# Squaring and applying key matrices on four quadrants of the array, in one kernel of an audio tower

## The chip, the cores and the metric

One core of a Trainium2 chip runs the whole program in one launch. The metric is the device time of that program in microseconds; a change is compared by the median of several runs on the same chip. All data are 32-bit floats.

## The reference

A batch of 64 signals of 20,000 samples is cut into frames of 256 samples at a hop of 128 and turned by a windowed cosine transform into 158 frames of 128 numbers, `h`. Each frame is one "chain" of 64 rows (the signals are the time axis of what follows). Then

```
n  = layernorm(h);  m = layernorm(n) * gamma + beta
q, k, v, rk, rv, b, rb = split(m @ W_slow.T)      # 8 heads of 64; q, k, rk softmaxed, b, rb through a sigmoid
for t in 64 steps:   W += b_t (v_t - W k_t) k_t^T ;          z_t = W q_t        # fast weights, linear
for t in 64 steps:   R += rb_t (rv_t - R rk_t) rk_t^T ;      h_t = z_t + R softmax(h_{t-1})
h = h + n + h_t @ W_out.T
h = h + ffn(layernorm(h))                         # 2 shared experts, 8 routed ones of which the 2 best count, gelu
```

The first loop is linear. Its updates `U = b (V - A U)`, with `A` strictly lower triangular and made of the grams of the keys, are found without a loop: `(I + L)^-1 = (I - L)(I + L^2)(I + L^4)...(I + L^32)` is applied to the scaled values. The updates of the second loop come from the same kind of solve with `rk`; only its `softmax(h)` needs the 64 steps in order.

## The kernel before

**Tiles.** Two chains make one tile of 128 partitions: chain 0 in partitions 0 to 63, chain 1 in 64 to 127. There are 80 tiles. `tiles_and_recurrence` does for each tile the transform (`frame_products`), two layer norms, the projections (`project_bkq`, `project_rk_v`, `project_rv`), the softmaxes, the transposition of the keys (`turn_keys`), the grams (`strict_grams`, `causal_grams`), the solve, the read-out `z` and the states of `R` at steps 32, 40, 48 and 56 (`make_levels`). These go to DRAM. Sixteen tiles (32 chains of 8 heads, 256 small recurrences) make a group, which the code and the prediction call a pair, for its two halves; a group's recurrence (class `Recurrence`) runs its 64 steps beside the sixteen tiles after it, on VectorE, ScalarE and GpSimd, in two halves `g` of 128 recurrences, one on each partition. It begins by loading what the sixteen tiles have stored (`load_pair`). The last recurrence runs beside `feed_forward`, which follows the tiles with its own program.

**The solve.** Two systems (first loop, second loop) of 8 heads are held in four units `u` of four heads: units 0 and 1 are the heads 0 to 3 and 4 to 7 of the first system, 2 and 3 those of the second. `PQ[u]` keeps a power `PW` and its transpose `Q`, 64x64 for each head and chain. `turn_first` makes the first transposes. A round (`round_`, levels 0 to 2) calls `product` for each unit: 8 products add `Q @ X` to X in the PSUM bank `xps`, 16 square `PW` and `Q` into one of three banks, `ring`. Every product is 64x64x64: the rows of a chain (`w in CHAINS`) go to the same rows of the result, so chain 0 uses the quadrant of the array from rows 0 to 63 to columns 0 to 63, and chain 1 the one from 64 to 127 to 64 to 127. ScalarE copies `ring` back to `PQ[u]` (`copy_powers`, L1127) and `xps` to `X` (`copy_x`, L1138). Level 3 squares `Q` alone (`copy_last`, L1131), and `finish_x` applies the 16th power twice more, in stages 4, 5 and 6. `start_x` puts the scaled values into `xps` by a product with the identity (L758).

**The ring.** All uses of the three banks are numbered in order within a tile (`TURN0`, `ROUND`, `KEYS`, ...); a use takes bank `use % 3` and waits (`take_ring`) until the last use of that bank has been read.

**Order.** Every engine's order of work is written out by hand in a `body` for a tile `i`. It does the solve of tile `i`, and beside it the front part of tile `rest = i + 1` and the transform of tile `ln = i + 2`. On TensorE: `turn_first`, the projections of `rest` and the rounds in turn, `frame_products(ln)`, causal grams, round 2, `turn_keys(rest)`, level 3, stages 4 to 6 with the strict grams of `rest` between them, `read_out`, `start_x(rest)`, `make_levels`. On ScalarE, VectorE and GpSimd pieces of the recurrence stand between the tile's operations: `recur(x, k, f, until)` issues those parts of the group's 64 steps whose place, by a hand-set weight for each part, lies between `f` and `until` of tile `k`. In a round on ScalarE ten such pieces, `meanwhile(0)` to `meanwhile(9)`, stand between the copies. The engines are in order, so a copy that waits for TensorE holds up the pieces behind it, and a piece that waits for VectorE holds up the copies.

**Loops.** Tile 0 and tiles 1 to 15 have no recurrence beside them, the latter in a loop of one tile; then come groups of sixteen tiles written out, in a loop of the groups, and the last sixteen.

**Loads and stores.** All are issued by SP in order. In a `body`, SP loads the frames of `ln` (it waits for `mdct_full`, that the transform before it is done), stores `rk` and the residual (`store_rk`, `store_res`), then waits for the solved X and stores u, z and the four levels, each in two DMAs, one for a chain:

```
if ln is not None:
    load_frames(ln)
if rest is not None:
    store_rk(rest)
if ln is not None:
    store_res(ln)
sp.wait_ge(x_ok, 12 * i + 12)
```

After a group's last tile, `load_pair` waits for all stores and issues the recurrence's loads on the same queue, ahead of the next tile's `load_frames`.

## Time and profile before

| | |
|---|---|
| runs shown | 7478.4, 7489.16, 7497.27 us (median 7489.16) |
| profiled execution | 7484.54 us, of which the span from first to last instruction is 7482.3 us |
| busy share of the span | TensorE matmul 79%, weight load 70%, ScalarE 61%, VectorE 59%, GpSimd 55% |
| granted TensorE clock, mean | 0.897 of 2.4 GHz |
| HBM | 188.07 MB read, 178.19 MB written |

The tiles take the first 5235 us or so, the feed-forward with the last recurrence the rest. A tile is counted here from the first L801 (`turn_first`) to the next. PE is TensorE, DVE VectorE, ACT ScalarE, POOL GpSimd. A product of 32-bit floats is two instructions in the trace, each with its own weight load, so a group of 8 products shows as x16. In a timeline a row's duration runs from the start of its first instruction to the end of its last, and groups overlap, because one instruction takes some 0.22 us from start to end while others start behind it: rates are read from the starts. "issue" as a releaser means that the profile shows nothing that was waited for.

### The profile page before, as it was taken

How to read it: one execution, taken by the hardware profiler on the slowest of the kernel's cores; microseconds unless marked ns; L12 is line 12 of the kernel's file. 1: busy time of each engine (PE TensorE's matmuls, PEld its weight loads, DVE VectorE, ACT ScalarE, POOL GpSimd, SP SyncE). 2: the span in 40 equal slices, each digit the busy share in tenths (PEclk: the TensorE clock that was granted, in tenths of full speed). 3: DMA queues.
4: the chain of work that ended last, by engine and by line, in shares of the span. 5: the costliest groups of instructions: out<-in, count | busy, mean ns of one | idle time of the engine just before them, and what ended most of it. 6: DMA issues, size and time to landing. Idle time of an engine off the chain costs nothing. (4 is left out here: it accounts for less than half of the span.)

```text
span 7482.3 us, 270118 instructions
## 1 busy us (share of the span) xinstructions
PE 5941.5 (79%) x110960; PEld 5243.8 (70%) x110960; DVE 4379.5 (59%) x8175; ACT 4588.5 (61%) x12584; POOL 4137.8 (55%) x1564
## 2 busy tenths in 40 slices
PE   8898878777688787788777788776578777778999
PEld 6787767666577676677666676666477666668888
DVE  3222267677577776677676676765556666663222
ACT  4444466666576666666666566665677676675444
POOL 0000058888478887488788388886255555551000
PEclk9999989899899988899898898987789888889999
DMA  2222322222322322322221322222200111000000
GB/s 42 50 42 50 86 65 52 59 68 71 99 51 45 98 70 40 105 51 67 68 66 36 113 51 67 59 69 61 95 25 20 39 44 44 10 20 17 20 17 11
DMA packets 778799, 404.41 MB, mean 54 GB/s; under 512 B 687242, under 2 KB 728468, under 8 KB 772116
## 3 DMA queue, kind: packets, MB, share of 16 engines
q1 hardware_dynamic: 777620, 387.35, 21.6%
q8 instruction: 903, 14.79, 0.8%
q14 instruction: 276, 2.26, 0.1%
HBM read 188.07 MB, written 178.19 MB: 49 GB/s over the span
## 5 line engine op out<-in xcount | busy, mean ns | idle before, releaser
L317 DVE TENSOR_REDUCE sums<-prod 128x64 f32<-128x4288 f32 (+31 forms) x640 | 1951.0, 3048 | 891.7 <-issue 614.5
L290 POOL TENSOR_TENSOR prod<-KU,expo 128x3840 f32<-128x3840 f32 x160 | 1154.3, 7214 | 0.0
L290 POOL TENSOR_TENSOR prod<-SA,expo 128x3840 f32<-128x3840 f32 x160 | 1153.2, 7207 | 0.0
L1588 PE MATMUL ffn_dn<-ffn_w,ffn_hid 128*128 128x128 f32 x6400 | 884.1, 297 | 242.9 <-ACT ffn_hid L1632 237.3
L1588 PEld LDWEIGHTS ffn_dn<-ffn_w,ffn_hid 128*128 128x128 f32 x6400 | 862.5, 211 | 290.2 <-ACT ffn_hid L1632 233.3
L1632 ACT ACTIVATE ffn_hid<-ffn_up,ffn_b 128x256 f32<-128x256 f32 x1600 | 661.6, 473 | 589.1 <-PE ffn_up L1577 585.5
L275 POOL TENSOR_TENSOR prod<-KU,expo 128x576 f32<-128x576 f32 (+11 forms) x240 | 708.2, 2965 | 544.5 <-ACT expo L379 544.1
L764 PE MATMUL xps<-X,PQ 64*64 64x64 f32 x20480 | 896.5, 231 | 112.9 <-ACT PQ L1131 83.9
L791 PE MATMUL ring<-PQ 64*64 64x64 f32 x20480 | 901.3, 227 | 96.1 <-ACT kqT L1116 68.1
L764 PEld LDWEIGHTS xps<-X,PQ 64*64 64x64 f32 x20480 | 784.4, 145 | 202.3 <-issue 201.8
L1577 PE MATMUL ffn_up<-ffn_x2T,ffn_w 128*128 128x256 f32 x3200 | 830.9, 404 | 56.5 <-ACT ffn_hid L1632 54.7
L791 PEld LDWEIGHTS ring<-PQ 64*64 64x64 f32 x20480 | 788.5, 143 | 103.4 <-issue 102.6
L1127 ACT COPY PQ<-ring 128x512 f32<-128x512 f32 x960 | 553.3, 583 | 382.4 <-PE ring L791 380.7
L288 POOL TENSOR_TENSOR tailprod<-tailKU,expo 128x64 f32<-128x64 f32 (+7 forms) x320 | 255.2, 798 | 861.5 <-ACT expo L379 861.5
L1577 PEld LDWEIGHTS ffn_up<-ffn_x2T,ffn_w 128*128 128x128 f32 x3200 | 614.9, 204 | 151.7 <-ACT ffn_hid L1632 70.0
L1278 POOL TENSOR_TENSOR soft<-expd,rowinv 128x512 f32<-128x512 f32 x240 | 248.9, 1051 | 850.9 <-DVE rowinv L976 850.9
L787 PE MATMUL ring<-PQ 64*64 64x64 f32 x15360 | 659.7, 222 | 61.8 <-ACT PQ L1127 36.4
L376 ACT ACTIVATE shift<-minus_max,einv 128x1 f32<-128x1 f32 x630 | 184.7, 293 | 798.9 <-DVE minus_max L321 797.6
L1138 ACT COPY X<-xps 128x512 f32<-128x512 f32 x960 | 559.7, 585 | 157.0 <-PE xps L764 151.5
L787 PEld LDWEIGHTS ring<-PQ 64*64 64x64 f32 x15360 | 571.6, 138 | 72.2 <-issue 71.1
L1711 DVE SCALAR_TENSOR_TENSOR ffn_acc<-ffn_dn,ffn_cw,ffn_acc 128x128 f32<-128x128 f32 x800 | 242.4, 345 | 602.9 <-PE ffn_dn L1588 601.7
L281 POOL TENSOR_TENSOR prod<-KU,scores 128x512 f32<-128x512 f32 (+11 forms) x240 | 556.1, 2371 | 22.6 <-DVE scores L303 22.4
(126 smaller groups left out, 10646.2 us busy)
## 6 DMA issues: line engine op xcount, KB each, us to landing
s_scratch<-level SPq DMA_DIRECT2D x640, 128.0 KB, 2.7
SA<-s_scratch SPq DMA_DIRECT2D x20, 2048.0 KB, 14.4
KU<-s_scratch SPq DMA_DIRECT2D x20, 2048.0 KB, 9.6
rk_scratch<-soft SPq DMA_DIRECT2D x160, 128.0 KB, 2.6
rkrow<-soft SPq DMA_DIRECT2D x80, 256.0 KB, 2.4
u_scratch<-X SPq DMA_DIRECT2D x160, 128.0 KB, 2.7
z_scratch<-zrow SPq DMA_DIRECT2D x160, 128.0 KB, 2.7
h_scratch<-Z SPq DMA_DIRECT2D x80, 256.0 KB, 3.2
```

The costliest lines, as they stand in the source:

```text
L275: eng.tensor_tensor(self.key_rows(g, n), self.KU[g][:, 0, 0:n, :], self.expo[g][:].unsqueeze(1).to_broadcast([P, n, D]), ALU.mult).then_in ...
L281: eng.tensor_tensor(self.value_columns(g, t, m, n), self.KU[g][:, 1, m:n, :], self.scores[g][:, m:n].unsqueeze(2).to_broadcast([P, n - m, ...
L290: pool.tensor_tensor(self.value_columns(g, t, m, D), self.state_of(g, t)[:, m:D, :], self.expo[g][:, m:D].unsqueeze(2).to_broadcast([P, D ...
L317: dve.tensor_reduce(self.sums[g][:, t % 2, :], self.value_columns(g, t, 0, columns(t)).rearrange("p s d -> p d s"), AX_X, ALU.add).then_in ...
L764: return pe.matmul(xps[u // 2][w, h, :], Q[u][w, n, :], rhs, start=False, stop=last, skip_group_check=True)
L787: pe.matmul(bank[w, n * S:(n + 1) * S], Q[u][w, n, :], PW[u][w, n, :], start=True, stop=True)
L791: sq = pe.matmul(bank[w, (4 + n) * S:(5 + n) * S], PW[u][w, n, :], Q[u][w, n, :], start=True, stop=True)
L1127: act.copy(PQ[u][:].rearrange("p k n c -> p (k n c)"), ring[use % 3][:]).then_inc(ring_read, 1)
L1138: act.copy(X[s][:], xps[s][:]).then_inc(x_ok, 1)
L1577: pe.matmul(up_half(n), w1[:, e, f * P:(f + 1) * P], x2T[par][:], start=True, stop=True)\
L1588: last = pe.matmul(dn[e % 2][:, k * IN:(k + 1) * IN], hid[e % 2][:, f, k * P:(k + 1) * P], w2[:, e, f, :], start=(f == 0), stop=(f == FC - 1))
L1632: act.activation(hid[e % 2][:, f, :], up_half(n), ACT.Gelu, bias=b1[:, n:n + 1])\
```

## The change

- **Units.** Unit `2s` holds the even heads of system `s`, unit `2s + 1` the odd ones. X and `xps` are split by parity: `X[odd]` has both systems' four heads of that parity.
- **Halves.** Even heads stay as they were. A power or X of an odd head changes its half of the partitions at every squaring (`half(odd, level, w)`): read from one half, written to the other. The odd heads so use the two quadrants from rows 0 to 63 to columns 64 to 127 and back; after four levels they stand in their own half again. `square` issues the products of both units of a system in turn, even chain 0, even chain 1, odd chain 0, odd chain 1, into two banks of the ring, both taken before the first product.
- **X.** `accumulate` does the additions of a system: for the first system it begins with two products with the identity, 64 rows and 512 columns each, that carry X of the odd heads to the other half (they replace that half of `start_x`, which now does the even heads alone), then the eight products of the even heads, then the eight of the odd. It waits for the copies of both X and of both units' powers.
- **Levels and grams.** `make_levels` takes two banks at a time and lets odd heads write the other half; the strict grams of the first system are issued in turn by parity. The first strict grams of `rest` move ahead of stage 4.
- **Order on ScalarE.** In a round: powers 0 and 1, X 0 and 1, powers 2 and 3, with the ten pieces between them; level 3 likewise. The wait for the u stores moves to the first of the two X copies.
- **SP.** Levels are stored in sixteen DMAs a tile instead of eight, u in four instead of two, each half as large. `load_frames(ln + 1)` is issued behind `store_res(ln)`, a tile earlier than before.
- **Readers.** `read_out` takes both X and so waits for x_ok 12 instead of 11; VectorE's masks write `PW[use]`.

```
@@ body on SP @@
-                if ln is not None:
-                    load_frames(ln)
                 if rest is not None:
                     store_rk(rest)
                 if ln is not None:
                     store_res(ln)
+                    if not (isinstance(ln, int) and ln + 1 >= TILES):
+                        load_frames(ln + 1)
...
@@ TensorE @@
-                for n in range(2):
-                    pe.matmul(xps[n][:].rearrange("p h d -> p (h d)"), ident, values[:, n, :], start=True, stop=False,
-                              skip_group_check=True)
+                pe.matmul(xps[0][:], ident, values[:].rearrange("p s (c b d) -> p s c b d", b=2, d=D)[:, :, :, 0, :],
+                          start=True, stop=False, skip_group_check=True)
...
+            def half(odd, level, w):
+
+                return CHAINS[(w + odd * level) % 2]
+
+            def square(i, level, s):
+
+                uses = [ROUND + 4 * level + 2 * s + odd if level < 3 else LAST + 2 * s + odd for odd in range(2)]
+                banks = []
+                for use in uses:
+                    banks.append(take_ring(i, use))
+                    pe.sem_inc(held_pe, 1)
+                for n in range(4):
+                    for odd in range(2):
+                        u = 2 * s + odd
+                        for w in range(2):
+                            at, to = half(odd, level, w), half(odd, level + 1, w)
+                            if level < 3:
+                                pe.matmul(banks[odd][to, n * S:(n + 1) * S], Q[u][at, n, :], PW[u][at, n, :],
+                                          start=True, stop=True)
...
+            def add_power(level, s, odd, n, w, last):
+
+                at, to = half(odd, level, w), half(odd, level + 1, w)
+                return pe.matmul(xps[odd][to, s, n, :], Q[2 * s + odd][at, n, :], x_rows(level, odd, at)[:, s, n, :],
+                                 start=False, stop=last, skip_group_check=True)
+
+            def accumulate(i, level, s):
+
+                q_use = TURN0 + 2 * s + 1 if level == 0 else ROUND + 4 * (level - 1) + 2 * s + 1
                 pe.wait_ge(ring_read, OWN_USES * i + own(q_use) + 1)
                 if level:
-                    pe.wait_ge(x_ok, 12 * i + 2 * (level - 1) + u // 2 + 1)
+                    pe.wait_ge(x_ok, 12 * i + 2 * level)
                 pe.sem_inc(held_pe, 1)
...
+                if s == 0:
+                    for w in range(2):
+                        at, to = half(1, level, w), half(1, level + 1, w)
+                        pe.matmul(xps[1][to, :, :, :], ident[at, at], x_rows(level, 1, at), start=True, stop=False,
+                                  skip_group_check=True)
+                for odd in range(2):
                     for n in range(4):
+                        for w in range(2):
+                            mm = add_power(level, s, odd, n, w, False)
+                    if s == 1:
+                        mm.then_inc(x_full, 1)
...
+                for n in range(0, len(LEVELS), 2):
+                    banks = [take_ring(i, LEVEL + n + odd) for odd in range(2)]
...
             def round_(i, level):
-                for u in range(UNITS):
-                    product(i, level, u)
+                for s in range(2):
+                    accumulate(i, level, s)
+                    square(i, level, s)
...
-                for u in range(UNITS):
-                    product(i, 3, u)
+                round_(i, 3)
+                if rest is not None:
+                    strict_grams(rest, 0)
                 for n in range(2):
                     finish_x(i, 4, n)
-                if rest is not None:
-                    strict_grams(rest, 0)
...
@@ ScalarE, a round @@
                 copy_powers(i, level, 0)
                 meanwhile(0)
                 meanwhile(1)
+                copy_powers(i, level, 1)
+                meanwhile(2)
+                meanwhile(3)
                 copy_x(i, level, 0)
-                meanwhile(2)
-                copy_powers(i, level, 1)
-                meanwhile(3)
                 meanwhile(4)
-                copy_powers(i, level, 2)
+                copy_x(i, level, 1)
                 meanwhile(5)
                 meanwhile(6)
-                copy_x(i, level, 1)
+                copy_powers(i, level, 2)
                 meanwhile(7)
+                meanwhile(8)
                 copy_powers(i, level, 3)
-                meanwhile(8)
                 meanwhile(9)
```

## Rows read from the trace of the kernel before

**Rows 1.** The stretches: busy us (instructions) per engine, granted clock, DMA share, GB/s.

```profile
core 0: us, PE busy (x) PEld busy (x) DVE busy (x) ACT busy (x) POOL busy (x), PEclk, DMA share, GB/s
42.60:850.00 807.40, 723.36 (x18738) 633.84 (x18737) 210.85 (x630) 374.58 (x735) 63.33 (x75) 0.95 0.25 44
...
1984.10:2073.80 89.70, 53.05 (x1251) 46.21 (x1252) 46.72 (x142) 43.79 (x126) 5.09 (x6) 0.80 0.51 170
2073.80:2374.90 301.10, 251.43 (x6247) 220.46 (x6248) 217.04 (x394) 207.48 (x613) 256.96 (x118) 0.93 0.25 51
2374.90:2984.10 609.20, 477.71 (x11241) 414.72 (x11241) 438.31 (x613) 395.17 (x1213) 505.58 (x165) 0.89 0.27 64
```

**Rows 2.** TensorE's timeline, 691 to 713, a tile alone: start, us, line, instructions.

```profile
691.77 0.68 PE L764 MATMUL xps<-values,PQ 64*64 64x64 f32 x16
...
699.43 0.68 PE L764 MATMUL xps<-X,PQ 64*64 64x64 f32 x16
699.95 0.63 PE L787 MATMUL ring<-PQ 64*64 64x64 f32 x16
...
705.18 1.13 PE L655 MATMUL ab<-wslow,normedT 128*128 128x512 f32 x2
...
712.36 0.46 PE L791 MATMUL ring<-PQ 64*64 64x64 f32 x10
```

**Rows 3.** TensorE's timeline, 660 to 692, the end of a tile alone.

```profile
675.48 1.98 PE L758 MATMUL xps<-values,masks 128*128 128x512 f32 x4
677.39 4.09 PE L853 MATMUL ring<-X,rkrow 32*64 32x64 f32 x128
685.06 3.68 PE L801 MATMUL ring<-masks,PQ 64*64 64x64 f32 x64 [3.58 <-issue]
```

**Rows 4.** TensorE's timeline, 3709.4 to 3710.35, where two grams meet.

```profile
3709.23 0.57 PE L826 MATMUL ring<-X,PQ 64*64 64x64 f32 x14
...
3709.76 0.80 PE L712 MATMUL ab<-rkT 64*64 64x64 f32 x27
```

**Rows 5.** TensorE's waits: over the span, then in first tiles of a pair.

```profile
PE ab L662 <- DMA frames<-in_frames: 112.0, 14, 23.3
...
PE ab L662 <- DMA frames<-in_frames: 23.3, 1, 23.3
...
PE ab L662 <- DMA frames<-in_frames: 16.9, 1, 16.9
```

**Rows 6.** TensorE's timeline: first and last groups of three rounds, two kinds of tile.

```profile
2203.00 0.68 PE L764 MATMUL xps<-values,PQ 64*64 64x64 f32 x16
...
2224.60 0.28 PE L791 MATMUL ring<-PQ 64*64 64x64 f32 x4
...
2583.70 0.68 PE L764 MATMUL xps<-values,PQ 64*64 64x64 f32 x16
...
2612.12 0.22 PE L791 MATMUL ring<-PQ 64*64 64x64 f32 x1
```

**Rows 7.** Waits of ScalarE and GpSimd, 2073.8 to 2374.9: us, times, longest.

```profile
ACT PQ L1127 <- PE ring L791: 12.8, 20, 1.6
...
ACT zrow L1148 <- PE ring L840: 2.5, 3, 1.2
...
POOL prod L275 <- ACT expo L379: 67.5, 21, 23.9
```

**Rows 8.** Waits of ScalarE, 2374.9 to 2984.1.

```profile
ACT shift L376 <- DVE minus_max L321: 124.1, 56, 4.0
ACT X L1138 <- PE xps L764: 17.6, 24, 1.4
...
ACT zrow L1148 <- PE ring L840: 2.3, 3, 1.1
```

**Rows 9.** DMA issues (KB each, us to landing) and waits of SP's queue.

```profile
res_scratch<-res SPq DMA_DIRECT2D x80, 64.0 KB, 1.6
...
SPq L618 <- ACT X L1138: 1343.8, 80, 48.4
```

**Rows 10.** The page's costliest groups: busy us, mean ns of one, idle before.

```profile
L1127 ACT COPY PQ<-ring 128x512 f32<-128x512 f32 x960 | 553.3, 583 | 382.4 <-PE ring L791 380.7
```

More of the change, by code:

```diff
@@ L466, in tiles_and_recurrence @@
         ring = [ps(f"ring{n}", [P, 512]) for n in range(3)]
-        xps = [ps(f"xps{n}", [P, H, D]) for n in range(2)]
+        xps = [ps(f"xps{n}", [P, 2, H // 2, D]) for n in range(2)]
         held = sem("held")
@@ L588, in store_levels @@
                     sp.sem_inc(held, 1)
+                    odd = n % 2
                     for w in range(2):
-                        sp.dma_start(s_d.rearrange("n (j w) h e d -> n w j e h d", w=2)[n, w, bass.ds(i, 1), :, :, :]
-                                     .rearrange("j e h d -> (j e) h d"), level[n][w * S:(w + 1) * S, :, :])\
-                            .then_inc(s_out, 16)
+                        rows = level[n][CHAINS[(w + odd) % 2], :, :].rearrange("p (m c) d -> p m c d", m=2)
+                        for m in range(2):
+                            dst = s_d.rearrange("n (j w) (c b) e d -> n w b j e c d", w=2, b=2)[
+                                n - odd + m, w, odd, bass.ds(i, 1), :, :, :].rearrange("j e c d -> (j e) c d")
+                            sp.dma_start(dst, rows[:, m, :, :]).then_inc(s_out, 16)
             def store_res(j):
@@ L741, in strict_grams @@
                     src = kqT[:, :, 0, :]
-                    gram(1, src, src, 0)
-                    gram(2, src, src, 1)
+                    pe.sem_inc(held_pe, 1)
+                    for c in range(H // 2):
+                        for odd, slot in ((0, 1), (1, 2)):
+                            rows = slice(odd * D, odd * D + D)
+                            for w in CHAINS:
+                                last = pe.matmul(ab[slot][w, c * S:(c + 1) * S], src[rows, c, w], src[rows, c, w],
+                                                 start=True, stop=True)
+                            if c == H // 2 - 1:
+                                last.then_inc(gram_full, 1)
                 else:
@@ new lines, in x_rows @@
+            def x_rows(level, odd, rows):
+                if level:
+                    return X[odd][rows, :, :, :]
+                return values[rows, :, :].rearrange("p s (c b d) -> p s c b d", b=2, d=D)[:, :, :, odd, :]
+            def add_power(level, s, odd, n, w, last):
+                at, to = half(odd, level, w), half(odd, level + 1, w)
+                return pe.matmul(xps[odd][to, s, n, :], Q[2 * s + odd][at, n, :], x_rows(level, odd, at)[:, s, n, :],
+                                 start=False, stop=last, skip_group_check=True)
@@ L780, in product @@
-                if u % 2:
-                    mm.then_inc(x_full, 1)
-                bank = take_ring(i, use)
-                pe.sem_inc(held_pe, 1)
-                if level < 3:
-                    for n in range(4):
-                        for w in CHAINS:
-                            pe.matmul(bank[w, n * S:(n + 1) * S], Q[u][w, n, :], PW[u][w, n, :],
-                                      start=True, stop=True)
-                for n in range(4):
-                    for w in CHAINS:
-                        sq = pe.matmul(bank[w, (4 + n) * S:(5 + n) * S], PW[u][w, n, :], Q[u][w, n, :],
-                                       start=True, stop=True)
@@ L793, in product @@
-                sq.then_inc(ring_full, 1)
+                if s == 0:
[3 more added lines that the diff above has]
+                                  skip_group_check=True)
+                for odd in range(2):
+                    for n in range(4):
+                        for w in range(2):
+                            mm = add_power(level, s, odd, n, w, False)
+                    if s == 1:
+                        mm.then_inc(x_full, 1)
@@ L984, in mask_strict_grams @@
                     h = 2 * c + odd
-                    last = dve.scalar_tensor_tensor(out=PW[2 * system + h // 4][:, h % 4, :],
+                    last = dve.scalar_tensor_tensor(out=PW[use][:, c, :],
                                                     in0=bank[:, c * S:(c + 1) * S],
@@ L1135, in copy_x @@
                 act.wait_ge(x_full, 12 * i + 2 * stage + s + 1)
-                if s == 1 and stage == 0 and not (isinstance(i, int) and i == 0):
-                    act.wait_ge(u_out, 32 * i)
+                if s == 0 and stage == 0 and not (isinstance(i, int) and i == 0):
+                    act.wait_ge(u_out, 64 * i)
                 act.copy(X[s][:], xps[s][:]).then_inc(x_ok, 1)
```

106 lines of the change are left out of this document (55 added, 51 removed).

## The prediction

> **What bounds the kernel now.** Read the stretches first [rows 1]. The 15 tiles of the first loop, which have no recurrence beside them, take 807.4 us, 53.8 us each, and TensorE is busy for 723.4 of them: that stage is TensorE's. Beside the recurrence there are three kinds of tile, and the pattern of sixteen comes four times: the first of a pair takes 89.7 us with every engine at or under 60%; the next five take 301.1/5 = 60.2 us with TensorE at 84% and GpSimd at 85%; of the last ten, nine take 609.2/9 = 67.7 us with GpSimd at 83%, TensorE 78%, VectorE 72%. The feed-forward behind them is not touched by the change, and the chain that ended last, which lies in it alone, says nothing about the tiles; so the tiles are read from TensorE's timeline and from the waits.
>
> TensorE's timeline of one round without the recurrence [rows 2] is gapless: groups of 16 instructions (8 products, two instructions each) every 0.467 us, twelve groups, 5.6 us, then the projection at 705.18. So a product costs 58 ns, with two quadrants of the array in use. Beside the recurrence the same three rounds [rows 6] run from 2203.00 to 2224.60, 21.6 us, in a tile of the 60 us kind: as fast as alone, where they go from 691.77 to some 712.8 [rows 2]. They take 28.4 us (2583.70 to 2612.12) in a tile of the 68 us kind: there TensorE is held up by others.
>
> **Squares on four quadrants.** A round has 32 additions to X (4 groups) and 64 squaring products (8 groups). After the change the even heads keep to two diagonal quadrants and the odd ones cross over, so a stream of squares names all four in turn. Can four run at once? The row that is nearest is where the products of two grams meet [rows 4]: L712 starts 27 instructions within 0.80 - 0.22 = 0.58 us, 22 ns each, against (0.63 - 0.22)/15 = 27 to 29 in a round. Two grams have four quadrants between them, but only overlap at the seam, so this row is a lower bound of the gain: 128 square instructions would take 2.8 us at 22 ns, 1.87 us if all four quadrants keep their 58 ns, and 3.73 us if nothing overlaps. I take 1.87: the row is a mixture of stretches at two and at four, and the second is what makes it faster than a round.
>
> The Trainium skill, "TensorE: Matmul & The Clock Gate", section "Wait — 56ns, not 53.3ns?", speaks against this: the starts of two matmuls, it says, never come closer than about 25 ns, however small they are. By that the 128 instructions would take 3.2 us. The L712 row disagrees with it at 22 ns; it is a rival below.
>
> **The swap.** X of the odd heads must change halves at each squaring too, so each of the four rounds gets two products with the identity of 512 columns on the two crossing quadrants. The nearest row is L758 [rows 3], 1.98 us for four instructions of that width, 0.48 each: two instructions on each quadrant are 0.9 us side by side, 1.8 us one after the other. Behind them come the even heads' additions (0.47 us) on the other two quadrants, and then the odd ones, which must wait. I take the two swaps side by side and the even additions beside them: +0.4 us a round (0.4 to 1.8). A round is then 4 x 0.467 + 1.87 + 0.4 = 4.15 us, 1.45 less; three rounds give 4.35 us a tile (bounds 0 and 5).
>
> The fourth round has half the squares: 3.73 - 0.93 + 0.4 = 3.2 us. I give it nothing: the two last copies of Q now stand behind both copies of X on ScalarE, and the early gram covers only 0.5 us of that. Moving this gram ahead of the next stage makes TensorE wait sooner for VectorE's residual, with the stage's 64 instructions queued behind it; 0 to 1.5 us, taken as 0, since that result is some 4 us old by then in a tile alone.
>
> **Start and levels.** One of two identity products goes: 2 x 0.48 = 0.96 us [rows 3]. The levels take 4.09 us now (128 instructions). In pairs on four quadrants they take 2 x 0.93 us, but the second pair takes a bank that the first must have left: a copy of 512 columns is 0.58 us [rows 10], about 0.8 us with its hand-over, so 2.7 us. The loop's turn-round that follows (L801, idle 3.58 us) waits for nothing in the profile and starts when the last 64 products are queued, so some 0.4 us of this is lost again. Together 0.96 + 1.0 = 2.0 us.
>
> So a tile alone saves 4.35 + 2.0 = 6.3 us; 16 tiles, **-101 us** (bounds -130 and 0).
>
> **Frames.** In the first tile of each pair TensorE waits for the frames, 23.3, 22.3, 16.9 and 21.6 us, 84.1 in four tiles [rows 5]; VectorE and ScalarE stand behind it, since both are in order. The load is queued behind the pair's big loads (DMA moves 170 GB/s in that tile, against 44 to 64 elsewhere [rows 1]). After the change it is issued a tile sooner, behind the store of the residual, whose own wait already implies the one on the frames' buffer; nothing on SP waits longer. What is late next is the recurrence's second load, wanted only a tile later. **-84 us** (bounds -60 and -84). The other eleven or so frame waits make up 112.0 - 84.1 = 28 us; a third of it, **-10**.
>
> **Tiles beside the recurrence.** Here the saving must pass through ScalarE, which copies every product and also serves the recurrence. In the five tiles of the 60 us kind ScalarE waits 49.7 us for TensorE (eight rows, the first and the last shown [rows 7]), 9.9 a tile; GpSimd's waits for ScalarE, 67.5 less the first one of 23.9, are 8.7 a tile, and no tile can gain more than that. Since the rounds run at TensorE's pace there, I take half of ScalarE's wait: 5.0 us x 20 tiles = **-100 us** (bounds 0 and -174). In the nine tiles of the 68 us kind the same eight waits are 66.1 us, 7.3 a tile [rows 8], while ScalarE's wait for VectorE's maximum is far longer; I take a third, 2.5 x 40 = **-100 us** (bounds 0 and -292).
>
> Against this: the next round's first additions now wait for both copies of X, where they waited for one, and squares take two of three banks at once, so TensorE may run less far ahead of ScalarE. In a tile alone, projections or grams of 1 to 2 us stand between rounds and hide it; beside the recurrence ScalarE reaches its second copy of X later. And TensorE, idle more often, may be granted less: the clock is 0.95 where it is busy for 90%, 0.93 and 0.89 at 84 and 78%, 0.80 at 59% [rows 1]; five points of busy share less would be some 0.03, 1.5 us of its 50 a tile, in tiles that it no longer bounds. For both, 0.7 us a tile x 60 = **+42 us** (bounds 0 and +318, from rival C).
>
> **SP.** Each tile has eight more level stores and two more u stores, each half as large. At the landing time of a 64 KB store, 1.6 us [rows 9], ten would be 16 us; SP waits 1343.8/80 = 16.8 us a tile at that very point (L618). No cost; without that cover the next tile's copies of the levels would wait, a whole tile later.
>
> **Sum.** From the profiled execution, 7484.5 us: -101 - 84 - 10 - 100 - 100 + 42 = -353, 7132. The median of the runs shown is 5 us above it: **7137 us**; its own range, 7040 to 7230.
>
> **Rivals.**
> A. The recurrence keeps its pace. For it: GpSimd is busy 83 to 85% [rows 1], and a state step needs VectorE and GpSimd one after the other. Against it: the 21.6 us of [rows 6]. All gains and costs in those 60 tiles vanish, frames and the first stage stay: 7484.5 - 101 - 94 + 5 = 7295.
> B. The seam's rate is all that the array gives. At 22 ns an instruction [rows 4] a round is 1.87 + 2.8 + 0.4 = 5.07 us, the levels 2.8 + 0.8 = 3.6: 1.6 + 0.1 + 0.96 = 2.6 us a tile instead of 6.3. That is -42 us in the first stage and 2.6/6.3 = 0.4 of the 200 beside the recurrence: 7484.5 - 42 - 80 + 42 - 94 + 5 = 7315. For it: no row shows more than a seam; against it: the seam holds stretches at two quadrants as well. The skill's rule above is this rival with 25 ns, some 30 us later.
> B0. The quadrants don't overlap at all, and the change does not do what it says: squares as now, four swaps 1.6 us, one identity product less 0.96: +0.6 us a tile, 76 tiles, +46; frames -94: 7441. The 27 instructions of [rows 4] speak against it.
> C. The slower one: the wait for both X. Its place is the first addition of each round beside the recurrence. ScalarE has then nothing to copy until TensorE has done additions (1.3 us) and a pair of squares (0.93): 2.3 us, less the two copies of about 0.5 that still stand there, 1.3 us, four times a tile: 5.3 us x 60 = +318, and no gain in these tiles. 7484.5 + 318 - 101 - 94 + 5 = 7612. It turns the sum positive from 195/60 = 3.3 us a tile on. Against it: recurrence work stands on ScalarE between the rounds.
> D. Faster than forecast: the 60 us tiles reach GpSimd's limit (8.7 x 20 = 174), the others half of ScalarE's wait (3.7 x 40 = 146), all frame waits go and the double wait costs nothing: 7484.5 - 101 - 112 - 174 - 146 + 5 = 6956.
>
> **Chances.** Forecast 0.44, A 0.19, D 0.13, B 0.08, B0 0.04, C 0.08, and 0.04 for gains and costs that cancel within 0.3%, 22 us, about what a measurement here can tell. Faster 0.88, same 0.04, slower 0.08. The range, 6940 to 7380, holds the forecast, A, B and most of D; it leaves out B0, C, the cancelling case and a quarter of D, 0.19.
>
> **What would show it.** In the first loop, rounds of about 4.2 us with square groups of 64 instructions in some 0.93 us; about 1.4 us there means B, 1.87 means B0. No wait for the frames in the first tile of a pair, and that tile near 68 us. GpSimd's busy share in the five tiles after it above 90% and their mean near 56 us; still 60 means A. ScalarE waiting longer than now for L791's successor at the first copy of each round means C. A saving of under 60 us in the first 16 tiles would make the prediction wrong in its main step, and one of over 5 us a tile in the 68 us tiles wrong in its caution.

## The result, and the profile after

The changed kernel takes 7467.95 us (median; 7450.14 to 7479.48) against 7489.37 us for the kernel before (7478.4 to 7505.75): a ratio of 0.9967, 95% interval 0.9958 to 0.9976. It is faster by about 21 us, where 353 us were forecast and the range ended 88 us below this time. The profiled execution took 7479.48 us, its span is 7477.1 us.

In the fences below a row of the stretches gives start and end, length, busy us and instructions of TensorE (PE), its weight loads, VectorE, ScalarE and GpSimd, then the granted clock, DMA share and GB/s. The stretches of the kernel after answer to [rows 1]:

```profile
core 0: us, PE busy (x) PEld busy (x) DVE busy (x) ACT busy (x) POOL busy (x), PEclk, DMA share, GB/s
87.40:858.80 771.40, 623.21 (x18946) 514.16 (x18946) 211.06 (x630) 356.72 (x735) 63.33 (x75) 0.92 0.27 48
1948.90:2027.00 78.10, 51.80 (x1263) 42.61 (x1263) 46.94 (x142) 43.22 (x126) 5.02 (x6) 0.74 0.60 198
2027.00:2336.10 309.10, 235.80 (x6317) 190.46 (x6318) 217.49 (x394) 206.18 (x613) 256.69 (x118) 0.86 0.25 50
2336.10:2969.60 633.50, 441.66 (x11369) 359.32 (x11370) 438.65 (x616) 397.14 (x1221) 507.66 (x167) 0.82 0.27 62
```

The first row is the 15 tiles of the first loop, from the start of tile 1 to that of tile 16 (tiles are numbered from 0); between the same starts the kernel before took 810.6 us. The 807.4 us of [rows 1] begin and end one tile earlier, with tile 0, which is outside the loop. So the first loop gained 39 us, and the first tile of a pair shown here 12. The next five tiles went from 301.1 to 309.1 us, the nine behind them from 609.2 to 633.5, though TensorE is busy for 16 and 36 us less. TensorE has less to do there and these tiles became longer. GpSimd's busy time stayed at 257 and 506 to 508 us. The frames are no longer waited for in these tiles; of the 112.0 us of [rows 5] one wait is left in the list of TensorE's waits over the span:

```profile
PE ab L669 <- DMA frames<-in_frames: 8.9, 1, 8.9
```

Did four quadrants overlap? TensorE's timeline of a tile alone (start, us, engine, line, operation, tiles, count, idle before and what ended it) answers to [rows 2]:

```profile
671.21 0.65 PE L825 MATMUL xps<-X,masks 64*64 64x512 f32 x2
...
672.66 0.69 PE L791 MATMUL ring<-PQ 64*64 64x64 f32 x32
673.15 0.68 PE L798 MATMUL ring<-PQ 64*64 64x64 f32 x32
673.61 0.96 PE L812 MATMUL xps<-X,PQ 64*64 64x64 f32 x32
...
675.67 1.12 PE L662 MATMUL ab<-wslow,normedT 128*128 128x512 f32 x2
...
687.10 0.69 PE L798 MATMUL ring<-PQ 64*64 64x64 f32 x32
689.19 0.69 PE L754 MATMUL ab<-kqT 64*64 64x64 f32 x32 [1.40 <-issue]
```

They did: 64 square instructions start within 0.95 us (672.66 to 673.61), 15 ns each, and the round ends 4.46 us after it began, where 4.15 was forecast. The Trainium skill, "TensorE: Matmul & The Clock Gate", section "Wait — 56ns, not 53.3ns?", has starts never closer than about 25 ns; the 15 ns here disagree, and the measurement decides. The last line shows what came in the place of the time saved: 1.4 us in which TensorE waits for nothing that the profile names.

### The profile page after: what moved, and what is told of

Its sections match the earlier page's. It is cut to its first block and busy times, and to the rows that moved or that the text cites. A ratio compares the mean times of both kernels' runs of the same rounds, so it can differ in the third digit from the quotient of the medians.

```text
span 7477.1 us, 273271 instructions
## 1 busy us (share of the span) xinstructions
PE 5550.3 (74%) x112080; PEld 4690.5 (63%) x112080; DVE 4376.3 (59%) x8175; ACT 4558.9 (61%) x12584; POOL 4139.9 (55%) x1564
## 5 line engine op out<-in xcount | busy, mean ns | idle before, releaser
L1622 PE MATMUL ffn_up<-ffn_x2T,ffn_w 128*128 128x256 f32 x3200 | 835.2, 406 | 56.3 <-ACT ffn_hid L1677 54.6
L1172 ACT COPY PQ<-ring 128x512 f32<-128x512 f32 x960 | 529.0, 587 | 326.9 <-PE ring L798 325.4
L1183 ACT COPY X<-xps 128x512 f32<-128x512 f32 x960 | 535.5, 588 | 207.4 <-PE xps L850 201.5
L812 PE MATMUL xps<-X,PQ 64*64 64x64 f32 x15360 | 631.3, 238 | 41.3 <-issue 25.8
L812 PEld LDWEIGHTS xps<-X,PQ 64*64 64x64 f32 x15360 | 560.4, 150 | 134.3 <-issue 134.1
L798 PE MATMUL ring<-PQ 64*64 64x64 f32 x20480 | 502.3, 230 | 100.0 <-issue 53.8
L303 DVE TENSOR_REDUCE scores<-prod 128x1 f32<-128x64 f32 (+31 forms) x320 | 396.8, 1249 | 285.9 <-POOL prod L275 285.3
L798 PEld LDWEIGHTS ring<-PQ 64*64 64x64 f32 x20480 | 435.4, 144 | 110.5 <-issue 110.0
L662 PE MATMUL ab<-wslow,normedT 128*128 128x512 f32 (+1 forms) x960 | 490.8, 637 | 0.5 <-ACT normedT L1140 0.5
```

The lines of the kernel that those rows point to most:

```text
L662: pe.matmul(ab[slot][:, 0:n], normedT[:], wslow[:, c:c + n], start=True, stop=True)\
L798: sq = pe.matmul(banks[odd][to, (4 + n) * S:(5 + n) * S], PW[u][at, n, :], Q[u][at, n, :], start=True, stop=True)
L812: return pe.matmul(xps[odd][to, s, n, :], Q[2 * s + odd][at, n, :], x_rows(level, odd, at)[:, s, n, :], start=False, stop=last, skip_group ...
L1172: act.copy(PQ[u][:].rearrange("p k n c -> p (k n c)"), ring[use % 3][:]).then_inc(ring_read, 1)
L1183: act.copy(X[s][:], xps[s][:]).then_inc(x_ok, 1)
L1622: pe.matmul(up_half(n), w1[:, e, f * P:(f + 1) * P], x2T[par][:], start=True, stop=True)\
```

## The experiments

Each kernel's time is a median, with its ratio to the kernel before on the same chip. For the tiles I use one view throughout, the starts of the 80 tiles on TensorE's timeline in the profiled execution, and give the mean us of each kind of tile (first loop: tiles 1 to 14; k is the place in a pair's sixteen, from 0):

| kernel | median us | first loop | first of a pair | next five | k = 6 to 14 |
|---|---|---|---|---|---|
| before | 7489 | 54.3 | 88.4 | 60.3 | 68.4 |
| after | 7468 | 51.7 | 78.8 | 61.5 | 70.0 |
| f1: frames | 7406 | 54.5 | 71.9 | 60.6 | 67.8 |
| e1: half the squares | 7393 | 49.3 | 85.8 | 60.3 | 68.3 |
| e2: split waits | 7431 | 53.1 | 77.3 | 61.2 | 68.4 |
| e3: unrolled | 7386 | 46.9 | 75.9 | 60.9 | 69.5 |
| g1: frames, unrolled | 7311 | 48.6 | 68.4 | 60.0 | 67.7 |
| g2: split, unrolled | 7381 | 48.0 | 74.7 | 60.9 | 69.2 |
| e4: two quadrants | 7445 | 54.4 | 74.3 | 61.1 | 68.6 |
| e5: joint waits | 7510 | 54.8 | 71.3 | 62.3 | 69.3 |
| e6: split stores | 7418 | 54.5 | 76.4 | 60.2 | 67.5 |
| e7: joint, read-out | 7494 | 54.6 | 73.7 | 62.3 | 68.8 |
| e8: joint, rounds | 7424 | 54.7 | 70.2 | 60.8 | 68.5 |
| h1: by systems | 7499 | 51.9 | 78.8 | 61.8 | 70.0 |
| h2: h1 unrolled | 7421 | 47.5 | 76.7 | 61.9 | 69.5 |

One profiled execution stands behind each row. Tiles that an edit does not touch moved too: tiles 16 to 78 together took 37 us less in e3 than in the kernel after and 28 less in g1 than in f1, some 0.5 us a tile, and the part behind the start of tile 79, whose code no edit changes, takes from 2328 (f1) to 2356 us (h2). So a difference of about half a microsecond a tile in this table shows nothing by itself.

**The frames alone (f1).** Kernel before with:

```diff
-                if ln is not None:
-                    load_frames(ln)
...
                     store_res(ln)
+                    if not (isinstance(ln, int) and ln + 1 >= TILES):
+                        load_frames(ln + 1)
```

> The kernel before, with one part of the change alone: each tile's frames are sent for by SyncE one tile earlier, after the stores, instead of at the head of the tile. Forecast step: the frame waits go, worth 84 us in the first tile of each pair and 10 us elsewhere, so 7395 us. What the trace after shows: the first tile of a pair became only about 10 us shorter, not 21, so by that trace the frames are worth 4 x 10 = 40 us and this kernel takes about 7450 us. If either holds, the rest of the change (four quadrants, its new order of units and waits) did not gain but cost 20 to 70 us, since the whole change gained 21 us. If this kernel gains under 10 us, the other parts carry the 21 us.

7406.03 us, ratio 0.9887 (0.9872 to 0.9902): the sum of the forecast (84 and 10) was nearly right, and this part alone beats the whole change. Its split was not: in the profiled executions the four first tiles gave 66 us, 16.5 each, and the other tiles 16 to 78 some 16. All the rest of the change together costs 62 us.

**Half the squares (e1).** Kernel before without the squares of PW:

```diff
-                if level < 3:
-                    for n in range(4):
-                        for w in CHAINS:
-                            pe.matmul(bank[w, n * S:(n + 1) * S], Q[u][w, n, :], PW[u][w, n, :],
-                                      start=True, stop=True)
```

> The kernel before, with the squares of the powers PW left out in rounds 0 to 2 (half of the squares of these rounds; the powers read as the identity from then on, which costs two products of 64 x 256 in three banks a tile, an estimate of 0.7 us). Order, banks and waits stay as they were. TensorE has about 1.87 us less to do in each of three rounds, as the change was to give, net some 4.9 us a tile. Theory 1 (lock-step: the quicker squares are worth what was forecast, and the change's new order of units, joint waits and pairs of banks gives it back): 16 x 4.9 = 78 us in the first sixteen tiles and about 150 us in the others by the shares of the forecast (half and a third of TensorE's waits), so 7260 us, and certainly under 7350. Theory 2 (the recurrence keeps the pace in the tiles beside it, whatever TensorE saves): 78 us in the first sixteen tiles and nothing beside the recurrence, so 7411 us, tiles of 60 and 68 us as before. Theory 3 (TensorE waits for its instructions or falls to a lower clock as it works quicker): first-loop tiles fall by some 2 us and not 4.9, so 7455 us.

7392.72 us, 0.9868 (0.9852 to 0.9884). Its stretches, of the same kinds of tile as above:

```profile
88.60:823.70 735.10, 661.90 (x16038) 565.10 (x16036) 211.00 (x630) 365.47 (x735) 63.32 (x75) 0.95 0.28 50
...
1989.60:2291.30 301.70, 241.32 (x5349) 205.81 (x5346) 217.15 (x394) 206.00 (x612) 256.93 (x118) 0.89 0.25 50
2291.30:2908.50 617.20, 447.44 (x9624) 381.56 (x9622) 439.00 (x616) 396.88 (x1223) 506.51 (x167) 0.86 0.27 64
```

Here TensorE is relieved without a change of order or waits. A tile alone gains the whole 5.0 us. Beside the recurrence these two kinds of tile do not move: five tiles 301.7 us against 301.1, and the kind of 68 us at 68.3; only the first tiles of the pairs are 2.6 us shorter. Theory 2 (7411 us) holds there: TensorE's squares were not what those tiles waited for. That the recurrence itself sets their pace is not shown by this. The clock also answers a part of a question here: it is granted less (0.93 to 0.89, 0.89 to 0.86) and the tiles are not longer. The 0.86 and 0.82 of the kernel after were not tried by themselves, but e7 below has longer tiles than f1 at nearly the same clock (0.91 and 0.89, against 0.92 and 0.90), so these tiles can grow without it.

**The waits for X taken apart (e2).** Kernel after with:

```diff
+                for odd in range(2):
+                    pe.wait_ge(ring_read, OWN_USES * i + own(q_use) + odd)
+                    if level:
+                        pe.wait_ge(x_ok, 12 * i + 2 * level - 1 + odd)
...
-                for h in range(H):
+                for h in (0, 2, 4, 6, 1, 3, 5, 7):
+                    if h == 1:
+                        pe.wait_ge(x_ok, 12 * i + 12)
```

> The kernel after, with its joint waits for X taken apart: the sums of the even heads wait for the even X and their own powers alone, those of the odd heads (with the change of halves) for the odd X; the read-out does the even heads first and waits for the odd X only ahead of the odd heads. Pairs of banks and the four-quadrant squares stay. Theory 1 (the joint wait holds TensorE and ScalarE in lock-step): one copy of X, 0.59 us, comes off each of three rounds and off the read-out, some 2 us a tile in 64 tiles beside the recurrence where ACT is late, 60 to 120 us: 7350 to 7410 us. Theory 2 (the recurrence sets the pace) or a lock-step by the banks alone: within 15 us of the kernel after, 7455 to 7480 us.

7430.61 us, 0.9918 (0.9905 to 0.9931): 37 us less than the kernel after, between the 60 to 120 expected if the joint wait holds the engines and the under 15 if it does not. In the profiled executions the tiles 16 to 78 fell from 4280.6 to 4208.0 us, 73 us, and the first loop gave 21 of it back. The edit also puts the change of halves behind the even heads' sums and waits for each unit's powers by itself, so the gain is that of all this together, and the read-out's share in it is not shown.

**The joint wait put into the old order (e5, e7, e8).** Kernel f1 with one or both of these lines (e7 the second, e8 the first, e5 both):

```diff
-                    pe.wait_ge(x_ok, 12 * i + 2 * (level - 1) + u // 2 + 1)
+                    pe.wait_ge(x_ok, 12 * i + 2 * level)
...
-                pe.wait_ge(x_ok, 12 * i + 11)
+                pe.wait_ge(x_ok, 12 * i + 12)
```

> The kernel before with the earlier frames and, in rounds 1 to 3 and the read-out, with TensorE made to wait for both copies of X where it waited for the one that it reads (the change's joint wait, alone, in the old order). Lock-step by the joint wait: the tiles beside the recurrence grow by 0.6 to 1.5 us, as splitting it took 0.3 and 1.5 us off, so 40 to 90 us above the 7406 us of the frames alone; the first loop grows by under 1 us a tile. If the joint wait only costs in the new order, where both copies stand behind two copies of powers, within 15 us of 7406 us.

> The kernel before with the earlier frames, and with the joint wait for X in the read-out alone: TensorE waits for the second copy of X too before its 16 products for Z, of which none reads it; the rounds wait as before. The kernel with both joint waits took 104 us more than the one with the frames alone (7510 and 7406), 1.7 and 1.55 us a tile beside the recurrence, and in the nine tiles its ScalarE waits 10.3 us for the read-out instead of 2.3, 0.9 us a tile. Theory 5 (the read-out carries the price: ScalarE has nothing else to copy between the last X and Z): 0.9 to 1.6 us a tile in 60 tiles, 7460 to 7510 us. Rival (the rounds carry it, as the forecast's rival C placed it): within 15 us of 7406 us.

> The kernel before with the earlier frames, and with the joint wait for X in the first sums of rounds 1 to 3 alone; the read-out waits for the first X as before. Theory 5 (the read-out carries the price): within 15 us of 7406 us, or at most the 0.6 to 0.7 us a tile that the read-out's own wait leaves over, 40 us. Rival (the rounds carry it): 1.5 us a tile and more, 7480 to 7510 us.

e5 7510.01 us, 1.0027 (1.0015 to 1.004); e7 7494.27 us, 1.0003 (0.9994 to 1.0012); e8 7424.26 us, 0.9905 (0.989 to 0.9921). Against f1's 7406 the read-out's wait costs 88 us, the rounds' 18, both 104 (40 to 90 were expected): they about add up. By the tiles 16 to 78 of the profiled executions it is 77, 22 and 87 us. Either way some four fifths lie at the read-out. Waits in the nine tiles (engine, output and line, what was waited for: total us, times, longest), first of f1, then of e7:

```profile
POOL tailprod L288 <- ACT expo L379: 93.4, 39, 6.7
...
ACT zrow L1149 <- PE ring L841: 2.3, 3, 1.1
```

```profile
POOL tailprod L288 <- ACT expo L379: 103.2, 40, 8.1
...
PE ring L841 <- ACT X L1139: 10.4, 9, 2.5
...
ACT zrow L1149 <- PE ring L841: 8.6, 8, 2.2
```

TensorE now waits for ScalarE's second copy (10.4 us), and then ScalarE for the read-out (8.6 us against 2.3). As I read these rows, two engines in order hand over to each other twice in a row with little between, and the recurrence's work queued on ScalarE behind Z starts later: GpSimd's wait for expo is 93.4 us in f1 and 103.2 here. The kernel after shows the same row, where the kernel before had 2.3 us [rows 8]:

```profile
POOL tailprod L288 <- ACT expo L379: 117.8, 42, 7.8
...
ACT zrow L1193 <- PE ring L881: 12.7, 8, 2.2
```

**Two quadrants at a time (e4).** Kernel e2 with the odd heads' squares behind the even ones and the second bank taken there:

```diff
-                for use in uses:
-                    banks.append(take_ring(i, use))
...
+                for odd in range(2):
+                    u = 2 * s + odd
+                    bank = take_ring(i, uses[odd])
```

> The kernel after with its X waits taken apart, and with the squares of the odd heads after those of the even ones: two quadrants at a time, and the second bank taken only ahead of the odd squares. The change of halves, the places of the heads and the grams stay. Theory 2 (the recurrence keeps the pace beside it; squares matter in the first sixteen tiles alone) with banks without effect: the first loop grows by about 3 x 1.9 + 0.9 = 6 us a tile, 96 us in all, nothing moves beside the recurrence: 7431 + 96 = 7527 us. Lock-step by pairs of banks: the first loop grows by the same, but the tiles beside the recurrence fall from 61.2 and 68.4 us to the 60.6 and 67.8 us of the kernel with the frames alone, and the first tiles of the pairs from 77 to 72 us: 7527 - 60 = 7467 us. If four quadrants are worth something beside the recurrence too, these tiles grow, and the time goes past 7560 us.

7445.37 us, 0.9943 (0.9929 to 0.9958). No expectation met. Beside the recurrence the five and the nine tiles stay (61.1 and 68.6 us, against 61.2 and 68.4), and the first tiles of the pairs are 3 us shorter. With e1, by which shorter squares give these tiles nothing, I take it that the pairs of banks cost nothing that shows; two quadrants and single banks were not tried apart. But a tile alone grew by 1.2 us and not by 6. Summed from TensorE's timeline over 13 tiles of the first loop, the busy time under the squares grew from 7.6 to 11.1 us a tile; the idle time before sums and squares fell from 3.55 to 1.4. So most of what four quadrants save comes back as idle time.

**The loop written out (e3, g1, g2).** Kernel after, f1 and e2, each with:

```diff
-            with eng.Fori(1, PT) as i:
+            for i in range(1, PT):
                 body(i, i + 1, i + 2, None, None)
```

> The kernel after, with the loop over the tiles 1 to 15 written out, so no branch back between these tiles; nothing else. In the trace after TensorE stands 4.94 us at the turn of each of these tiles and 1.4 us in two places of a tile where no semaphore is late. Theory 3a (the turn of the loop costs it): about 3.5 us for each of 15 tiles, 52 us, so 7416 us, while the two stalls of 1.4 us stay. Theory 3b (the supply of instructions as such): the turn becomes cheap but stalls appear elsewhere, gain under 20 us: 7448 to 7468 us. Theories 1 and 2 say nothing of it. The tiles beside the recurrence stay as they are in each case.

> The kernel before with the earlier frames and with the loop over the tiles 1 to 15 written out: two quadrants and the old order of units everywhere. In the kernel before TensorE stands 3.6 us at the head of each of these tiles, in the unrolled kernel after 1.25 us. If the branch back alone costs it, 15 x 2.4 = 35 us come off the 7406 us of the kernel with the frames alone: 7370 us. If the new order was needed to gain 4.8 us a tile from unrolling (its turn was 5.2 us), the gain is under 35 us. Beside the recurrence nothing moves by either.

> The kernel after with both: X waits taken apart and the loop over tiles 1 to 15 written out. If the two gains are of different places (waits: the tiles beside the recurrence, unrolling: the first loop), they add up: 7468 - 37 - 82 = 7349 us. If the stalls of TensorE in a tile come from where the blocks of its instructions fall (in the first loop the split kernel lost 1.45 us a tile against the kernel after, though it waits for less), the first-loop tiles come near the 46.9 us of the unrolled kernel after, or below; if the split itself costs there, near 48.4.

e3 7385.88 us, 0.986 (0.9845 to 0.9875); g1 7311.49 us, 0.9766 (0.9753 to 0.9779); g2 7380.51 us, 0.985 (0.9837 to 0.9863). The first loop was most of it, in either order (68 and 85 us in the profiled executions): 4.8 us a tile in e3, 5.9 in g1, which is more than the 2.4 expected from the gap alone. Most of the rest is the clock. Stretches around a turn, first of the kernel before, then of g1:

```profile
676.00:681.40 5.40, 5.40 (x132) 4.27 (x130) 0.00 (x0) 1.93 (x4) 0.00 (x0) 1.00 0.52 81
681.40:686.00 4.60, 1.02 (x22) 0.97 (x20) 0.00 (x0) 0.58 (x1) 0.00 (x0) 0.77 0.56 126
686.00:691.00 5.00, 5.00 (x57) 3.99 (x54) 0.25 (x1) 1.98 (x6) 0.00 (x0) 0.53 0.90 143
```

```profile
677.00:682.00 5.00, 4.83 (x92) 3.55 (x94) 1.65 (x4) 2.01 (x7) 0.00 (x0) 1.00 0.88 181
682.00:687.00 5.00, 5.00 (x177) 5.00 (x172) 2.07 (x4) 3.37 (x6) 1.04 (x1) 1.00 0.48 88
```

Before, TensorE stands 3.6 us at the branch and then works for some 5 us at a granted 0.53, the lower of its two levels (1.2 of 2.4 GHz); the 64 turning products of [rows 3] took 3.68 us where g1's take 2.08. In g1 the gap is 0.79 us and the clock stays at 1.00. The gap is 2.8 us of g1's 5.9, and 5 us at 0.53 instead of 1.00 are an estimate of 2.4 more. The gains of e2 and e3 did not add up (g2 7381, not 7349). The best kernel measured is g1, with two quadrants and the old order.

**Stores (e6).** Kernel f1 with each store of a level and of u in two halves:

```diff
-                    for w in range(2):
-                        sp.dma_start(s_d.rearrange("n (j w) h e d -> n w j e h d", w=2)[n, w, bass.ds(i, 1), :, :, :]
...
+                        for odd in range(2):
...
+                            sp.dma_start(dst, src[:, odd, :, :]).then_inc(s_out, 16)
```

> The kernel before with the earlier frames, and with each store of a level and of u taken apart into two of half the size (even and odd heads), as the change has them: 20 stores a tile for 10; TensorE, ScalarE and their waits are as before. In the trace after, SyncE issues sixteen level stores in 15.2 us at the turn of a pair where the kernel with the frames alone issues eight in 8.3, and VectorE waits 15.3 us for the first rows of Z instead of 5.7. Theory 4 (SyncE's longer queue delays the load of the next pair): the first tile of each pair grows from 72 to about 78 us, four times 6 to 7 us, 24 to 28 us in all: 7432 us; the other tiles stay at 60.6 and 67.8. If the longer queue also delays the loads of the recurrence within a pair, these grow by the 0.6 us that the kernel with the split waits has above it, 36 us more: 7470 us. If the stores cost nothing, as forecast: 7406 us.

7417.84 us, 0.9898 (0.9877 to 0.9919), an interval that overlaps f1's. The first tile of a pair grew by 4.5 us, four times 18, and the other kinds of tile did not grow: theory 4 in place, about two thirds in size. SyncE's issues at the turn of a pair, in f1 and then in the kernel after (start, us, line, count):

```profile
3022.20 8.33 SPq L590 DMA_DIRECT2D s_scratch<-level  x8
```

```profile
3034.59 15.19 SPq L595 DMA_DIRECT2D s_scratch<-level  x16
```

A store half as large takes as long to issue, some 1 us, and the next pair's load stands behind them: VectorE's wait for Z is 34.9 us over the span before, 62.4 after, 32.4 in f1 and 65.5 in e6.

**X finished by systems (h1, h2).** Kernel after (h2 also with the loop written out):

```diff
+                    for odd in range(2):
...
+                        elif odd == 0:
+                            pe.wait_ge(x_ok, 12 * i + 11)
...
+                act.copy(Xs[:, :, s, :, :], xpss[:, :, s, :, :]).then_inc(x_ok, 1)
```

> The kernel after, with the last stage of X done by systems instead of by even and odd heads: TensorE adds the last powers to the first system in both banks, ScalarE copies that system's half of the two banks in one instruction of 512 columns, and only then come the second system's sums and its copy. So the read-out, which needs the first system alone, stands behind the second system's sums and waits for no second copy of X. In the old order the read-out's wait for the second copy cost 88 us. If the same wait is what the change loses in its own order, 60 to 90 us come off the 7468 us of the kernel after: 7380 to 7410 us, and ScalarE's wait for the read-out in the nine tiles falls from 12.7 us to under 5. If the new order loses its time elsewhere (pairs of banks, copies of X behind one another), within 20 us of 7468 us.

> The same, with the loop over the tiles 1 to 15 written out. If the two gains are of different places, 82 us more than the kernel above, 7300 to 7330 us: then the four quadrants, so ordered, are level with the old order with frames and unrolled loop (7311 us), or some 10 us ahead of it by the first loop. If the read-out is not the cause, about 7386 us, as the unrolled kernel after.

7498.53 us, 1.0008 (0.9996 to 1.0019), and 7420.62 us, 0.991 (0.9894 to 0.9927): slower by 31 and 35 us than without the edit; no expectation met. ScalarE's wait for the read-out fell as meant, from 12.7 to 5.9 us, but the second system's sums must now wait until the first copy has left the bank:

```profile
ACT X L1197 <- PE xps L883: 22.6, 15, 2.2
...
PE xps L883 <- ACT X L1197: 10.0, 9, 3.5
...
ACT zrow L1209 <- PE ring L894: 5.9, 6, 1.1
```

One hand-over in series was exchanged for another. It does not clear the read-out, and does not refute it: that the joint wait has a price in the change's own order rests on e2 alone, as far as it took the wait apart (the odd heads still waited there).

## Why the prediction was wrong

**Squares, swap, start and levels: right in TensorE's busy time, wrong in what reaches the end.** Summed from TensorE's timeline over 13 tiles of the first loop, busy time fell from 48.5 to 41.7 us a tile, by 6.8. The forecast's net 6.3 stood for 7.5 of busy time less 1.2 of new idle time, 0.8 between the pairs of levels and 0.4 at the loop's turn. Idle time rose from 5.9 to 10.1: 0.8 between the pairs of levels, as forecast, but 1.6 at the turn of the loop, 1.7 ahead of the moved grams and 0.6 within sums and squares, less 0.4 in smaller places. So a tile saved 2.6 us: the terms that failed are the turn (0.4 set), the moved grams (taken as 0, at most 1.5, as a wait for VectorE; the profile names no releaser) and the stalls within a round, at which I set nothing. "A saving of under 60 us in the first 16 tiles", the sign I set for a failed main step, is what came: 41.

**Beside the recurrence: the step that failed most.** "I take half of ScalarE's wait ... a third" gave 200 us; e1, with 5.0 us a tile taken off TensorE, shows none in these tiles. An engine's waits say how long it stood, not that the tile ends sooner when they go. Rival A had it right that these gains vanish (its 7295 us missed by the first loop and by the joint wait; that the recurrence is what holds these tiles stays unproven), and the rows that spoke for it, GpSimd at 83 to 85%, were there; the 21.6 us of [rows 6] only showed that the rounds of TensorE were not stretched, which is no sign that the tile waits for them.

**Joint wait and clock: right mechanism, too small, wrong place.** 42 us were set. The joint waits in the old order cost 104 us (e5), some 1.6 us a tile beside the recurrence. Rival C, which has this mechanism, put 5.3 us a tile on the rounds; the rounds' wait alone measures 18 us in all (e8), and some four fifths lie at the read-out (e7), whose edit from 11 to 12 I had not costed at all. Rival C was right that beside the recurrence a wait is not hidden, and that it costs on top of gains that don't come.

**Frames: right in sum, not in its split.** 94 forecast, 83 to 89 measured alone (f1 against the two medians of before), of which the first tiles of the pairs gave 66 and not 84. In the kernel after some 18 us of it went again, to the stores (e6).

**SP: wrong.** "No cost", since SyncE waits anyway; at the turn of a pair nothing covers it (e6: 4.5 us a pair).

**Rivals and chances.** A result within 22 us of the kernel before, where gains and costs cancel, is what came; I had given it 0.04. In rival B the last figure was wrong: at 25 ns an instruction its own sum gives some 7386 us, 70 and not 30 later. The groups of 64 square instructions at 0.95 us (0.93 in the forecast, 1.4 in B, 1.87 in B0) show that B and B0 were wrong about the array.

In the profiled executions the account from f1 to the kernel after closes: -43 in the first loop, -3 ahead of it, +27 in four first tiles of pairs, +18 in twenty tiles of the next five, +78 in 36 of the following nine, -8 in the last tiles of pairs, +10 behind the start of tile 79: +80 before rounding, and the spans are 7397.4 and 7477.1. What stays open: with its waits split (e2) the kernel's tiles still lie 0.6 us above f1's, and neither banks (e4) nor stores (e6) show why; it is little more than untouched tiles moved. Why a turn of the loop costs 5.2 us in the new order and 3.6 in the old stays open too.

## What to carry to other kernels

Before pricing a faster stage, relieve the engine by leaving work out, as in e1: if the tiles don't move, doing that work faster gains nothing there, while a wait that comes with it can still cost (e5: 104 us). Where two in-order engines hand a result back and forth at the end of a chain, count the hand-overs in series, also those of a single changed number in a wait. And a loop's turn on a busy engine cost here its gap and the slower clock behind it, 4.8 and 5.9 us a turn.

## What the runs showed of the hardware

TensorE can wait for its instructions. Leaving aside the turn of the loop and the waits for ScalarE's copies at levels and read-out, TensorE stood still for over 0.7 us in 13 tiles of the first loop 19 times in the kernel after (29.2 us in all), 39 times in e2, 30 in e3, 40 in g2 and 21 in e4. The old order has such stalls too, fewer or shorter: 13 in the kernel before (12.9 us in all), one a tile in the midst of the read-out's products, 17 in f1 and 10 in g1. One of the kernel before:

```profile
674.51 1.03 PE L840 MATMUL ring<-X,AT 64*64 64x64 f32 x29 [1.31 <-issue]
```

Every one of these stalls ended between 1.0 and 1.7 us after a transfer on the queue of instructions had ended; by chance some 15% would, though many recur at the same place from tile to tile and so are not independent. The traffic of the kernel after between 665.6 and 667.4, and queue 8 on its page:

```profile
q1 hardware_dynamic: 518, 0.13, 45.8%
q8 instruction: 1, 0.02, 5.2%
```

```profile
q8 instruction: 907, 14.86, 0.9%
```

That one transfer ended at 667.2; TensorE, idle from 667.16, went on at 668.56. Its recorded instructions, 2 x 112080, come to 247 for each of the 907 transfers of 16 KB; in e1, with 28,800 instructions fewer than in the kernel before, that queue has 795 transfers where it had 903. A round's squares on four quadrants are 256 of them in 1.9 us, on two quadrants in 3.7; the transfers around there begin 4 us apart. That TensorE waits for them is inferred from these times, from e2, where a few more instructions moved the stalls to other lines, and from e3, where writing the loop out took 11 of the 13 stalls ahead of the moved grams away and brought 14 at a group of squares; no run changed the supply itself.

The Trainium skill, "Runtime: NRT & Kernel Launch", section "Instruction fetch mechanics", says that a taken branch to a place outside what has been fetched breaks the sequential fetching ahead and stalls. The runs agree: a mean gap of 3.6 (kernel before) to 5.2 us (kernel after) at each turn of the first loop, 0.8 to 1.25 when it is written out. The same section calls the crossing from one block to the next mostly hidden. If the stalls above are such crossings, the kernel after agrees for most of its 156 transfers in those 13 tiles, and not for the 19 that cost 29.2 us.
